# Cross attention's scores with the context on the partitions, softmax over partitions and blocks

## The edit

Scores are computed with the keys on the partitions and both query heads side by side (16 blocks of [128 keys x 256]). ScalarE copies them to SBUF with the mask as its bias. VectorE takes the maximum over the blocks; it is turned by TensorE, reduced, spread over the partitions by a matmul with ones, copied back and subtracted from all scores by VectorE. ScalarE applies the exponential in four calls of 1024. VectorE adds the probabilities over the blocks in two strided passes, and a matmul with ones adds over the partitions. The 32 transposes of the probabilities are gone; their split parts are in a ring of four. V is projected in the first head step of its own pair, not at the end of the pair before.

```diff
 # ScalarE
-def softmax(h, j):
-    act.wait_ge(negmax_ready, 2 * h + j + 1)
-    act.activation(a.p[:, j, :], a.p[:, j, :], ACT.Exp, bias=a.negmax[:, j:j + 1],
-                   scale=SCALE, accum_out=a.psum[:, j:j + 1]).then_inc(exp_done, 1)
+def copy_scores(h, fills):
+    for u in fills:
+        ...
+        for q in range(2):
+            i, at = 2 * u + q, slice(q * 2 * SEQ, (q + 1) * 2 * SEQ)
+            n = h // KVH * SB + i
+            ins = act.activation(prob(u)[:, at], A[u % 3][:, at], ACT.Identity, bias=a.mask_bias[:, n:n + 1])
+        ins.then_inc(scores_copied, 1)
+def copy_max(h):
+    act.wait_ge(norm_moved, MOVES * h + SPREAD)
+    act.activation(a.rb[:, :], A[0][:, 0:2 * SEQ], ACT.Copy).then_inc(mb_ready, 1)
+def exp(h, k):
+    act.wait_ge(shifted, CH * h + k + 1)
+    act.activation(prob(2 * k, 2), prob(2 * k, 2), ACT.Exp, scale=SCALE).then_inc(exp_done, 1)
 # VectorE
-def scores(h, ot_of=None):   # 8 x tensor_tensor_reduce 128x512, per j reduce and scale the maximum
+def find_max(h, ot_of=None):
+    for u in range(1, GR):
+        ...
+        dve.tensor_tensor(a.acc[:, :], prob(0) if u == 1 else a.acc[:, :], prob(u), ALU.max).then_inc(max_step, 1)
+    ...
+    dve.tensor_tensor(a.acc[:, 0:2 * SEQ], a.acc[:, 0:2 * SEQ], a.acc[:, 2 * SEQ:4 * SEQ], ALU.max).then_inc(max_step, 1)
+def row_max(h):
+    dve.wait_ge(norm_moved, MOVES * h + TURNED)
+    dve.tensor_reduce(a.rowmax[:, :], A[2][:, 0:2 * SEQ].rearrange("p (j s) -> p j s", j=2), AX.X, ALU.max)...
+    for j in range(2):
+        dve.tensor_scalar(a.rb[:, j * SEQ:(j + 1) * SEQ], t.ident[:, :], a.rowmax[:, j:j + 1], None, ALU.mult)...
+def shift(h, k):
+    dve.wait_ge(mb_ready, h + 1)
+    blocks = prob(2 * k, 2).rearrange("p (i s) -> p i s", i=4)
+    dve.tensor_tensor(blocks, blocks, bc(a.rb[:, :].rearrange("p (i s) -> p i s", i=1), 1, 4), ALU.subtract)...
+def add_probs(h, half):
+    dve.wait_ge(exp_done, CH * h + 2 * half + 2)
+    dve.tensor_reduce(a.acc[:, half * 2 * SEQ:(half + 1) * 2 * SEQ],
+                      prob(4 * half, 4).rearrange("p (i s) -> p s i", i=8), AX.X, ALU.add).then_inc(sum_step, 1)
 def inverse_sum(h):          # before: on [128 x 2] and two diagonals; now:
+    dve.reciprocal(a.rb[:, :], A[1][:, 0:2 * SEQ]).then_inc(norm_made, 1)
 # VectorE's order, second head step of a pair
+find_max(second, ot_of=first); lo_k(after, (0,)); row_max(second); shift(second, 0); shift(second, 1)
+lo_k(after, (1,)); lo_p(second, (0, 1)); shift(second, 2); lo_p(second, (2,)); lo_k(after, (2,))
+lo_p(second, (3,)); shift(second, 3); add_probs(second, 0); lo_p(second, (4, 5)); lo_k(after, (3,))
+lo_q(after); add_probs(second, 1); lo_p(second, (6, 7)); inverse_sum(second); scale_out(second)
 # TensorE
-def turn_probs(h, r):        # 4 transposes of 128x128, 8 times a head step
-def broadcast_inverse(h):    # one fp32 matmul 128x256
+def turn_max(h):             # waits for max_step; 2 transposes
+def broadcast_max(h):        # one fp32 matmul 128x256
+def broadcast_sum(h):        # waits for both passes of add_probs; two fp32 matmuls 128x256
 def scores(h, ...):
-    split3(pe, A[u % 3][:, :], [((a.q_hi[:, j, :], a.q_lo[:, j, :]), (a.k_hi[:, at], a.k_lo[:, at]))], ...)
+    if u >= 3:
+        pe.wait_ge(scores_copied, GR * h + u - 2)
+    elif h:
+        pe.wait_ge(norm_made, MADES * (h - 1) + INVERSE)
+    for q in range(2):       # [128 keys] x [both heads' 256 queries]
+        s = slice((2 * u + q) * P, (2 * u + q + 1) * P)
+        split3(pe, A[u % 3][:, q * 2 * SEQ:(q + 1) * 2 * SEQ], [((a.k_hi[:, s], a.k_lo[:, s]), (q_hi, q_lo))], ...)
 # TensorE's order, one pair; before: scores, K, probabilities, scores, K, probabilities, next V
+scores(first, range(GR))
+for f in range(FILLS):
+    project_v(p, f)          # turn_max after f=0, broadcast_max after f=1, project_out of the head before after 2 and 6
+weigh_values(first) with halves of project_k(second) between, broadcast_sum(first) before groups 6, 7
+scores(second, range(6)); project_out(first, 0); scores(second, range(6, GR))
+project_k(after, 0); turn_max(second); project_k(after, 1, (0,)); broadcast_max(second); project_k(after, 1, (1,))
+project_out(first, 1); project_k(after, 2); weigh_values(second, (0,)); project_k(after, 3, (0,))
+weigh_values(second, (1,)); project_k(after, 3, (1,)); weigh_values(second, (2, 3, 4, 5))
+broadcast_sum(second); weigh_values(second, (6, 7))
+# last head step: turn_max, project_out(first, 1), broadcast_max, weigh_values(range(GR)), broadcast_sum
```

More of the change, by code:

```diff
@@ L111, in attention_block @@
     q_hi, q_lo = sem("q_hi"), sem("q_lo")
[L112 to L117, removed]
+    mask_moved = sem("mask_moved")
+    scores_filled, scores_copied, max_step, mb_ready, shifted, exp_done, sum_step = (
+        sem(n) for n in ("scores_filled", "scores_copied", "max_step", "mb_ready", "scores_shifted", "exp_done", "sum_step"))
+    norm_moved, norm_made = sem("norm_moved"), sem("norm_made")
+    TURNED, SPREAD, SUMMED, MOVES = 1, 2, 3, 3
+    ROWMAX, DIAG, INVERSE, MADES = 1, 3, 4, 4
+    pt_hi, pt_lo, pv_done = sem("pt_hi"), sem("pt_lo"), sem("pv_done")
+    ot_ready, ot_hi, ot_lo = sem("ot_ready"), sem("ot_hi"), sem("ot_lo")
+    out_filled, out_read = sem("out_filled"), sem("out_read")
     last_loaded, last_hi, last_lo = sem("last_wo_loaded"), sem("last_wo_hi"), sem("last_wo_lo")
@@ L236, in _ @@
                 turning = after == KVH
+                load_wk(after)
+                if p:
+                    load_wo(2 * first)
+                if after == HEADS:
+                    sp.wait_ge(wk_lo, HEADS)
+                    sp.wait_ge(wv_lo, HEADS)
+                    sp.dma_start(a.kv_nat[:, :, :, :].rearrange("p w k d -> p (w k d)"), Wo[(UNITS - 1) * P:UNITS * P, :]).then_inc(last_loaded, 16)
+                load_wo(2 * first + 1)
+                load_wv(after + 1)
                 if turning:
@@ L294, in _ @@
             split_wv(1)
-            split_wk(1)
-            split_wo(0)
             for p in range(PAIRS_OF_HEADS):
                 first, second, after = 2 * p, 2 * p + 1, 2 * p + 2
+                split_wk(second)
+                if p:
+                    split_wo(2 * first - 1)
+                split_wo(2 * first)
+                split_wv(after)
                 split_wk(after)
-                split_wv(after)
+                if after == HEADS:
+                    split_wo(LAST)
                 split_wo(2 * first + 1)
@@ L398, in hi_ot @@
                 act.activation(a.ot_hi[:, :], OT, ACT.Copy).then_inc(ot_hi, 1)
[L400 to L408, removed]
             act.wait_ge(ln_chain, 1)
@@ L439, in _ @@
             act.activation(a.psum[:, 0:1], t.eps[:, 0:1], ACT.Exp)
-            v_steps(0)
             for p in range(PAIRS_OF_HEADS):
                 first, second, after = 2 * p, 2 * p + 1, 2 * p + 2
[L443 to L447, removed]
-                hi_q(second)
[L449 to L455, removed]
+                copy_scores(first, range(3))
+                if p:
+                    hi_ot(first - 1)
+                copy_scores(first, range(3, GR))
+                hi_v(p, 0)
+                hi_v(p, 1)
+                copy_max(first)
+                exp(first, 0)
+                hi_v(p, 2)
+                exp(first, 1)
+                hi_wk(second)
+                hi_p(first, (0,))
+                hi_v(p, 3)
+                if p:
+                    hi_wo(2 * first - 1)
+                exp(first, 2)
+                hi_p(first, (1,))
+                hi_v(p, 4)
+                exp(first, 3)
+                hi_p(first, (2,))
+                hi_v(p, 5)
+                hi_p(first, (3,))
+                hi_q(second)
+                hi_v(p, 6)
+                hi_wo(2 * first)
+                hi_v(p, 7)
+                hi_p(first, (4, 5))
+                hi_k(second, (0,))
+                hi_p(first, (6, 7))
+                hi_k(second, (1,))
+                hi_wv(after)
+                hi_k(second, (2, 3))
                 hi_wk(after)
-                hi_wv(after)
                 if after == HEADS:
@@ L461, in _ @@
                     act.activation(wo_split(LAST, True), a.kv_nat[:, :, :, :].rearrange("p w k d -> p (w k d)"), ACT.Copy).then_inc(last_hi, 1)
-                softmax(second, 0)
-                hi_wo(2 * first + 1 if after < HEADS else LAST - 1)
-                softmax(second, 1)
+                    hi_wo(2 * first + 1)
+                copy_scores(second, range(3))
+                hi_ot(first)
+                copy_scores(second, range(3, GR))
                 if after == KVH:
-                    for i in range(EARLY_TURNS - 2, SB - 2):
+                    for i in range(4):
@@ L467, in _ @@
                         hi_ctx(1, i)
-                    hi_p(second, range(2))
-                    for i in range(SB - 2, SB):
+                    hi_wo(2 * first + 1)
+                    copy_max(second)
+                    hi_ctx(1, 4)
```

(301 more changed lines are left out.)

258 lines of the change are left out of this document (82 added, 176 removed).

## What the kernel has to compute

```python
# x [2,128,1024], ctx [2,2048,512], 16 query heads, 8 key/value heads, head size 128
q = (layernorm(x) @ Wq)      # -> [B, 16, 128, 128]
k = (ctx @ Wk)               # -> [B, 8, 2048, 128], each used by two query heads
v = (ctx @ Wv)
scores = where(mask, einsum('bhtd,bhsd->bhts', q, k) / sqrt(128), -inf)
attn = nan_to_num(softmax(scores, axis=-1), nan=0.0)
x = x + einsum('bhts,bhsd->bhtd', attn, v).reshape(B, 128, 2048) @ Wo
x = x + ssm(layernorm(x))    # state-space mixer, not touched
x = x + moe(layernorm(x))    # 16 experts, top 6, not touched
```

## Where the time went without the edit

| | before |
|---|---|
| median of 3 runs | 2022.08 us (2021.75 to 2022.91) |
| profiled execution, its own time | 2023.75 us |
| its span in the trace | 2021.8 us |
| PE busy | 1941.7 us (96%) |
| DVE busy | 1250.4 us (62%) |
| ACT busy | 899.3 us (44%) |
| POOL busy | 877.2 us (43%) |

### Profiler output for the unedited kernel

One profiled execution on the slowest core, in us unless ns is written; L12 is line 12 of the kernel. 1 busy time (PEld: TensorE's weight loads), 2 busy tenths in 40 slices (PEclk: granted clock), 3 DMA queues, 4 the chain that ended last, 5 costly groups with the idle time before them and its releaser, 6 DMA issues. The chain is left out here.

```text
span 2021.8 us, 35206 instructions
## 1 busy us (share of the span) xinstructions
PE 1941.7 (96%) x13398; PEld 1789.4 (89%) x13398; DVE 1250.4 (62%) x2224; ACT 899.3 (44%) x1364; POOL 877.2 (43%) x448
## 2 busy tenths in 40 slices
PE   7999999789999996899999989999999999999998
PEld 6989889578989976899999888999999999999998
DVE  5353443445454466787887877666666666666664
ACT  4343443334343453555555544444444444444442
POOL 0111112011111222656555555666666666666664
PEclk9999999989999998999999989999999999999999
DMA  7311111211101123445488389999999999999990
GB/s 224 100 32 43 37 37 45 71 58 39 51 27 37 43 83 89 125 141 146 139 184 203 82 160 181 181 188 196 183 191 192 187 192 191 187 189 194 186 183 21
DMA packets 336309, 254.55 MB, mean 126 GB/s; under 512 B 52389, under 2 KB 327143, under 8 KB 336137
## 3 DMA queue, kind: packets, MB, share of 16 engines
q1 hardware_dynamic: 336136, 252.25, 59.9%
HBM read 251.14 MB, written 1.05 MB: 125 GB/s over the span
## 5 line engine op out<-in xcount | busy, mean ns | idle before, releaser
L1610 POOL TENSOR_TENSOR f_w_lo<-f_wt,f_w_hi 128x1024 fp32r<-128x1024 f32 x198 | 537.1, 2713 | 312.4 <-ACT f_w_hi L1606 308.3
L70 PE MATMUL bank<-t_xn_hi,f_w_hi 128*128 128x256 f32 (+1 forms) x2120 | 599.2, 283 | 7.6 <-DVE f_w_lo L1222 2.6
L71 PE MATMUL bank<-t_xn_lo,f_w_hi 128*128 128x256 f32 (+1 forms) x2120 | 595.8, 281 | 0.0
L72 PE MATMUL bank<-t_xn_hi,f_w_lo 128*128 128x256 f32 (+1 forms) x2120 | 595.6, 281 | 0.0
L70 PEld LDWEIGHTS bank<-t_xn_hi,f_w_hi 128*128 128x128 f32 (+1 forms) x2120 | 402.6, 190 | 14.5 <-issue 2.8
L71 PEld LDWEIGHTS bank<-t_xn_lo,f_w_hi 128*128 128x128 f32 (+1 forms) x2120 | 402.5, 190 | 5.1
L72 PEld LDWEIGHTS bank<-t_xn_hi,f_w_lo 128*128 128x128 f32 (+1 forms) x2120 | 402.1, 190 | 0.0
L1606 ACT ACTIVATE f_w_hi<-f_wt 128x1024 fp32r<-128x1024 f32 x297 | 314.0, 1057 | 81.0 <-DVE f_wt L1596 80.9
L1596 DVE STREAM_TRANSPOSE f_wt<-f_nat 128x512 f32<-128x512 f32 x396 | 245.7, 678 | 0.0
L1795 DVE TENSOR_TENSOR f_sgc<-bank,r_comb 128x256 f32<-128x256 f32 x99 | 42.0, 424 | 257.8 <-ACT bank L1711 253.3
L1711 ACT ACTIVATE bank<-bank 128x256 f32<-128x256 f32 x99 | 36.4, 368 | 336.8 <-PE bank L72 336.7
(11 more groups left out here) (304 smaller groups left out, 4160.7 us busy)
## 6 DMA issues: line engine op xcount, KB each, us to landing
f_nat<-in_L_ffn_w SPq DMA_DIRECT2D x352, 256.0 KB, 6.7
f_rows<-in_L_attn_in_proj_w SPq DMA_DIRECT2D x264, 128.0 KB, 2.9
m_nat_c<-in_L_attn_out_proj_w SPq DMA_DIRECT2D x32, 512.0 KB, 4.1
f_cols<-in_L_ffn_w SPq DMA_DIRECT2D x32, 512.0 KB, 11.4
f_rows<-in_L_ffn_w SPq DMA_DIRECT2D x32, 512.0 KB, 11.4
a_w_nat<-in_L_xattn_Wo SPq DMA_DIRECT2D x31, 512.0 KB, 3.7
f_cols<-in_L_ffn_w SPq DMA_DIRECT2D x32, 384.0 KB, 8.4
f_nat<-in_L_ffn_shared_w SPq DMA_DIRECT2D x44, 256.0 KB, 6.6
```

Source lines behind the costliest of these rows:

```text
L70: pe.matmul(out, sh, mh, start=first and i == 0, stop=False)
L71: pe.matmul(out, sh, ml, start=False, stop=False)
L72: mm = pe.matmul(out, sl, mh, start=False, stop=last and i == n - 1)
L1610: return eng.tensor_tensor(f.w_lo[:, at.par, w, :], f.wt[:, at.par, w, :], f.w_hi[:, at.par, w, :].bitcast(F32), ALU.subtract)
```

## Timing with the edit

Slower: a run takes 6.5% more time than it did.

The kernel after takes 2154.33 us (median of 4, 2149.69 to 2160.23) beside 2022.49 us before: a ratio of 1.065, 95% interval 1.0622 to 1.0679. It is slower by about 132 us, and all of it lies in the attention: the mixer's first statistics on VectorE start at 905.92 us instead of 771.52, 134.4 us later, and the whole span grows by 131.4. The profiled execution spans 2153.2 us.

What follows compares the result with a forecast made beforehand. TensorE was taken to bound attention, busy for 79.45 of 80 us. Work saved, present waits gone, new waits, last head and first heads: -30 - 4 - 3 + 26 + 7 + 2 = -2 us, so 2020 us, range 1998 to 2045.

Steps and rivals of the forecast that it cites:

- TensorE saves 1.9 us a head: Attention on TensorE: 3.4 us a head go, about 0.3 and 1.2 come back; 30 us saved in 16 heads.
- The place of the waits: Pairs of heads: the first hides its softmax behind V, the second has only K and one output projection.
- Waits of 4.4 us a pair, 26 us in six pairs: Second heads: VectorE done about 18 us from the spread maximum on, TensorE has 15 us of work; adds 26 us.
- A sum over 2048 about 2.2: VectorE's two sums a head: each about 2.2 us, twice a shift of 1024 elements.
- a slower end: Eight second heads: strided sums at half the assumed rate cost 4.4 us more in each, making 2055 us.
- the work listed: VectorE from the spread maximum on: four shifts, three splits of K, eight of probabilities, two sums; about 18 us.
- the turn of the batch: Attention between batches: 3 us of present waits gone, its other idle time stays.
- the beginning and the last head: First heads may lose 2 us together; the last head becomes a VectorE chain, 7 us longer.
- The rival: Softmax order in attention keeps a loss of its own: 2030 us or more with all three relieved; no chance given.

## Looking back

### Why the prediction was wrong

The prediction said 2020 us, no change to speak of, with up to 2045: TensorE saves 30 us of work and VectorE's new chain hands nearly all of it back as waits. It measured 2154.

The main cause is VectorE's length in the second head of each pair, and within it the two passes that add the probabilities. With the sums cut to 32 columns, all else kept, the kernel took 2061 us: the passes cost 93 us of the 2154. With the same passes reading neighbours instead of one element in 256 it took 2094 us: the stride alone costs 60. The costs told here overlap: the sums, GpSimd's part and the reciprocal take 93, 47 and 11 us singly and 137 together.

Point by point:

- **TensorE saves 1.9 us a head.** Right, nearly. With VectorE and GpSimd relieved (the sums and the reciprocal left out, GpSimd's subtractions cut short), TensorE is busy for 77.59 us a pair against 81.06 before, 1.7 us a head.
- **The place of the waits.** Right: V hides most of the first head's softmax and the second head bears 12.3 of the 15.7 idle us of a pair. But V doesn't hide all: 3.4 us a pair were waited for V's own low parts, which queue on VectorE behind the passes.
- **Waits of 4.4 us a pair, 26 us in six pairs.** This is the step that failed: a pair waits for 15.7 us. The 4.4 came from 18 us of VectorE's work behind the spread maximum in the second head, against 15 us of TensorE's. The operations that it named add up to 15.8 us at its own prices; for the other 2.2 it gave no source. In a regular second head of the kernel after, VectorE took 23.1 us from the first shift to the last split, with TensorE busy for 15.4 of them. With the sums over neighbours and GpSimd's subtractions cut short it took 16.5 us, and TensorE was busy for 13.6. The points below say what made the difference.
- **"A sum over 2048 about 2.2" us.** This is the largest part of it. A pass took 3.75 us, and 2.27 with stride 1, so the estimate was good for a pass that the change doesn't have. The passes were read from their element count; their access pattern was named only as the way to a slower end, priced at 2055 us, and given too little weight. That price was too low as well: the stride made a pass only 1.65 times as long, and yet cost 60 us, where 35 had been put down for twice as long. Without the stride a pair took 9.4 us less: 3.9 were waits in the second head, 1.7 waits in the first, and 3.9 work of TensorE, at a granted clock of 0.99 instead of 0.95; the price had only the first of these. The Trainium skill, SBUF — State Buffer, in its note on cachelines, says that reads are at full rate while they stay within 16 bytes and pay when each goes to a new line; the 1.65 times measured here agree in direction. VectorE: DVE Perf Modes in the Trainium skill, the rules for kernel authors, says to expect `tensor_reduce` at its base rate and calls it the slowest operation of the engine. The rate agrees: 2048 elements in 2.27 us are 1.1 ns each, and the shift's 1024 in 1.22 us are 1.2. The rank doesn't: the reciprocal of this kernel took 6.8 ns a column.
- **GpSimd wasn't in the sum.** The probabilities' low parts now read only SBUF, where they read PSUM before, and the diagonals and q's low part, which never did read PSUM, now fall beside GpSimd's subtractions of weights. Diagonals of 0.28 us took up to 2.36, q's low part up to 1.98 instead of 0.42, the probabilities' up to 2.22 instead of 0.69. With GpSimd's subtractions cut short all diagonals took 0.28 to 0.29 us and the kernel 2107 us, so this costs 47 us. The Trainium skill, SBUF — State Buffer, section on the two separate sides, states it as an exclusive lock on a port pair that both engines share, held for the whole instruction; here two diagonals that began 0.06 us behind a GpSimd operation of 2.34 us took 2.56 together, which agrees, and so does a GpSimd operation that began within a shift and took 3.10 us.
- **The reciprocal was not in the work listed.** It went from 2 to 256 columns and from 0.15 to 1.75 us. Replaced by a multiplication of 0.42 us it gave back about 11 us, with runs that spread widely.
- **The clock wasn't in the sum.** Idle TensorE was charged for its wait only. The same matmuls kept it busy for 83.33 us a pair at a granted clock of 0.95, and for 77.59 at 1.00: 5.7 us a pair come behind the waits, about 5 of them, by the granted clock, as stretches at half the full 2.4 GHz (0.21 us between matmuls of 256 columns instead of 0.12).

A pair's balance: 15.1 us more idle, 5.7 us more for slowed work, 3.5 us less work, together 17.3 of the 17.4 us measured, where the prediction had about 0.6. Six such pairs make 104 us, the pair with the turn of the batch adds 9, where the prediction took 3 off, and the beginning and the last head 20, where the prediction had 9.

The stride and GpSimd are not the whole miss. With the sums over neighbours and GpSimd's subtractions short together, the kernel took 2063 us, still 18 above the range. A pair took 86.1 us there: 5.5 us of waits in the second head, where 4.4 were expected, and 1.9 in the first, where next to nothing was; the reciprocal is still whole there.

The rival, that the new order is too tightly chained whatever VectorE's operations cost, falls as a main cause. With the sums, the reciprocal and GpSimd's part gone together, the kernel took 2017 us, 0.3% under the one before. What the order costs by itself is 2.6 us a pair of waits, most of the saved work. How much each of the remaining waits at the start, at the turn and in the last head costs wasn't isolated.

### What to carry to other kernels

An operation whose cost is taken from its element count needs its stride beside it: find a row with the same access pattern, or take the worse price as the likeliest. Operations of VectorE that read only SBUF can stand still beside GpSimd (here splits, diagonals and a maximum did, reductions didn't), so lay GpSimd's timeline over the new order before counting on VectorE's slack. And where an engine at its limit begins to wait for some microseconds at a time, price the matmuls behind the wait at half clock too: here slowed work came to 5.7 us on 15.7 us of idle time. That is no fixed share: with the sums over neighbours it was 1.9 us on 10.1.

### What the runs showed of the hardware

- A reduction of 128x2048 fp32 to 128x256 took 3.75 us with its inner axis one element in 256, and 2.27 us with neighbours.
- A reciprocal of 128x256 fp32 from PSUM took 1.75 us, a multiplication by a constant over the same 0.42 us.
- A 128x128 multiplication of an SBUF tensor by a column took 0.28 us alone and up to 2.36 us beside a GpSimd subtraction of 128x1024. Whichever of the two engines began first kept its time and the other took longer: in 15 of the 64 shifts a GpSimd subtraction began, and these shifts took 1.22 us as the others did, while GpSimd's subtractions of 128x1024 among them took 3.09 to 3.10 us. Six that began within a maximum read from PSUM took 2.34.
- Low parts of K, which read PSUM, took at most 0.68 us when they began within a GpSimd subtraction, and reductions of 128x2048 in SBUF 3.63 to 3.75, both no longer than beside an idle GpSimd.
- ScalarE's copy of 128x256 with a bias from PSUM took 0.47 to 0.60 us each, but six in a row took 2.30 together, so they started 0.38 us or less apart.
- The granted clock fell behind a wait of 5.04 us (0.50 from 700 to 703 us) and also behind one of 2.71 (0.72 from 676 to 679 us). In the kernel with sums over neighbours it stayed at 1.00 behind such a wait of 2.71 us, at 725 us.
